# Two stages of a two-layer network in one block: experts, then the state-space scan

### What is the reference?

```python
x = ln(x + attention(x)); x = ln(x + masked_cross_attention(x, ctx))
x = ln(x + experts(x))         # third: router, softmax, top 2 of 8, silu(x@gate+b) * (x@up+b) @ down + b
x = ln(x + mamba_memory(x))    # fourth
x = ln(x + cross_attention(x, ctx)); x = ln(x + grouped_experts(x))

def mamba_block(x, ...):                      # twice, each on rmsnorm(x)
    xm, res = split(x @ in_w.T + in_b)        # u and z
    xm = silu(causal_conv_4_taps(xm) + conv_b)
    x_dbl = xm @ xp_w.T                       # rank (64), B (16), C (16)
    delta = softplus(x_dbl[..., :64] @ dt_w.T + dt_b)
    h = h * exp(delta * A) + (delta * xm) * B # scan over time, 256 x 16 states
    y = (h * C).sum() + xm * D_ssm
    return (y * silu(res)) @ out_w.T + out_b
```

### What was edited?

The two phases become one block. The experts' functions for each engine take a `guest`, which is called after (on GpSimd before) each step and places the state-space stage's preparation between the steps. The step numbers run over both groups, 0 to 31. The PSUM tiles of both stages share the banks, and every first use waits for the host stage's last use. The second half of the B and C buffers and `x1` are placed where the experts' tiles were; the second experts' weights (3 MB), loaded at the start of the kernel before, are fetched after the second pair's rows.

```diff
-def moe_phase(nc, phases, x, weights, split_weights, const, grouped, out=None, stored=None):
+def experts(nc, stack, phases, x, weights, split_weights, const, grouped, out=None, stored=None):
...
+    def sync(sp):
+        clear(sp, retired)
...
+                guest(STEPS * g + k)          # PE, ACT, DVE: after a step; POOL: before it
...
         x_parts(0, 0)                         # ACT
+        guest(-1)
         exp_logits(0)
...
-                            if k == 7:
+                    if k == (7 if grouped else 6):
                                 norm(g - 1, 1 - slot)
...
+    TURN, LAST_STEP = 25, 31
...
+    def sync(sp):
+        for dst, src in ((w_tap[:], streams["s_taps"].partition_broadcast(128)), ...):
+            sp.dma_start(dst, src).then_inc(taps_in, 16)
...
+            if g == 1:
+                sp.wait_ge(x_ready, B)
...
+            if g == 1:
+                later["weights"].fetch(sp)
...
     # TensorE
-                pe.wait_ge(d_ok, 2)
-                pe.wait_ge(zeroed, 4)
-                spare = y_ps[:].rearrange("p h (b t) -> p (h b) t", b=G)
-                turn_x(0)
-                keep_warm(nc, const, spare, 6)
-                project_u(0)
-                project_z(0)
-                keep_warm(nc, const, spare, 8)
+        def lead(step):
+            if step == TURN:
+                weights.wait(pe)
+                turn_x(0)
+            if step == LAST_STEP:
+                project_u(0)
+                project_z(0)
+        yield lead
                 project_bc(0, 0)
-                keep_warm(nc, const, spare, 2)
                 project_delta(0)
                 turn_x(1)
                 project_u(1)
                 project_z(1)
...
     # ScalarE
+        def prepare():
+            weights.wait(act)
+            act.wait_ge(taps_in, 64)
+            nc.scalar.activation(neg_a[:]..., w["a_log"][:], ACT.Exp).then_inc(a_exp, 1)
             ...                               # the 7 activations of ln_gamma and memory
+            nc.scalar.mul(neg_a[:], neg_a[:], -1.0).then_inc(a_ok, 1)
+        def lead(step):
+            if step == -1:
+                prepare()
+            if step == TURN - 2:
+                squares(0)
+            if step == TURN - 1:
+                act.wait_ge(half_ok, 1)
+                act.wait_ge(zeroed, 3)
+                scale_x(0)
+            if step == TURN + 1:
                 copy_x(0)
+            if step == TURN + 2:
                 squares(1)
+        yield lead
+        act.wait_ge(u_bias_ok, 4)
                 copy_u(0)
                 copy_z(0, 0)
                 silus(0, 0)                   # for pair 0 without the table load behind it
                 copy_bc(0)
                 scale_x(1)
+        nc.scalar.preload_act_table_set("natural_log_exp_and_others")
                 softplus(0, 0)
                 copy_x(1)
...
     # VectorE
+        def lead(step):
+            if step == 1:
+                prepare()                     # zero_row, u_bias, d_diag, memory
+            if step == LAST_STEP:
+                ...                           # clears the decay banks
+        yield lead
                 log1p(0, 0)
                 deltas(dve, nc.vector, 0, 0)
+        scan(0, 0)
+        scan(0, 1)
...
     # GpSimd
+        def lead(step):
+            if step == -1:
+                prepare()                     # waits for the taps; memsets, w_tap x 4, early_w
+            if step == TURN - 1:
+                inverse_rms(0)
+            if step == TURN + 4:
                 inverse_rms(1)
+        yield lead
+        push(0, 0, 0)
...
+def experts_and_states(nc, em, ss):
+    with nc.Block() as block:
...
+        @block.tensor
+        def _(pe):
+            run = ss.tensor(pe)
+            em.tensor(pe, next(run))
+            next(run, None)
```

More of the change, by code:

```diff
@@ L13 @@
 from contextlib import ExitStack
+from dataclasses import dataclass
+from typing import Callable
 import numpy as np
@@ L74, in sem, with clear @@
         return sem
+def clear(sp, sems):
+    for sem in sems:
+        sp.sem_clear(sem)
 class Phases:
@@ L92, in clear_past, with no_guest @@
     def clear_past(self, sp):
-        for sem in self.past:
-            sp.sem_clear(sem)
+        clear(sp, self.past)
     def end(self):
         for stack in (self.past_stack, self.stack):
-            stack.close()
+            if stack is not None:
+                stack.close()
+@dataclass
+class Engines:
+    sync: Callable
+    tensor: Callable
+    scalar: Callable
+    vector: Callable
+    gpsimd: Callable
+@dataclass
+class Host:
+    sems: dict
+    taps_in: object
+def no_guest(step):
+    pass
 def seqs(x, first, count):
@@ L1424, in ssm_phase @@
-def ssm_phase(nc, phases, x, x1, weights, const, streams):
+    s = Scope(nc, stack, "gm" if grouped else "em", phases)
+    retired = phases.past
+    xT = s.sb("xT", [128, 2, 2, N], FP16)
+    logits = s.sb("logits", [128, G, E])
+    neg_max = s.sb("neg_max", [128, G])
+    prob = s.sb("prob", [128, G, E])
+    denom = s.sb("denom", [128, G])
+    best = s.sb("best", [128, G, E // 2])
+    ahead = s.sb("ahead", [128, G, E, E])
+    tied = s.sb("tied", [128, G, E, E])
+    rank = s.sb("rank", [128, G, E])
@@ new lines, in experts @@
+    gated, upped, activated = s.sem("gated"), s.sem("upped"), s.sem("activated")
+    hidden, hid_high_ok = s.sem("hidden"), s.sem("hid_high_ok")
+    hid_low_dve, hid_low_pool, downed = s.sem("hid_low_dve"), s.sem("hid_low_pool"), s.sem("downed")
+    biased, begun, added = s.sem("biased"), s.sem("begun"), s.sem("added")
+    stat, parts, aggr, var_ok, rstd_ok, out_ok = s.sem("stat"), s.sem("parts"), s.sem("aggr"), s.sem("var_ok"), s.sem("rstd_ok"), s.sem("out_ok")
+    POOL_LOW = tuple(k for k in range(STEPS) if k % 4 != 3)
@@ new lines, in scalar, with x_parts, exp_logits, copy_weights @@
+    def scalar(act, guest=no_guest):
+        def x_parts(g, slot):
+            act.wait_ge(x_turned, g + 1)
+            nc.scalar.copy(xT[:, slot, 0, :], front_a[:]).then_inc(x_high, 1)
+        def exp_logits(g):
+            act.wait_ge(shifted, g + 1)
+            nc.scalar.activation(prob[:], logits[:], ACT.Exp).then_inc(exped, 1)
+        def copy_weights(g):
+            act.wait_ge(w_turned, g + 1)
+            after(act, biased, g)
+            nc.scalar.copy(weight_T[:], front_a[0:E, :]).then_inc(w_copied, 1)
+        def activate(g, k):
+            n = STEPS * g + k
+            act.wait_ge(gated, n + 1)
+            after(act, hidden, n - 1)
+            bias = {} if grouped else {"bias": w["gate_b"][:, k:k + 1]}
+            nc.scalar.activation(act_gate[:, k % 2, :], gate_ps[:, k % 2, :], ACT.Silu, **bias).then_inc(activated, 1)
+        def high(g, k):
+            n = STEPS * g + k
+            act.wait_ge(hidden, n + 1)
+            after(act, downed, E * g + k // F2 - SLOTS // F2 + 1)
+            nc.scalar.copy(hid_high[:, k % SLOTS, :], hid[:, k % 4, :]).then_inc(hid_high_ok, 1)
+        def body(g, slot):
+            for k in range(STEPS):
+                if not is_at(g, 0) or k >= FIRST:
+                    activate(g, k)
+                if k >= 1:
+                    high(g, k - 1)
+                elif not is_at(g, 0):
+                    high(g - 1, STEPS - 1)
+                if not grouped and is_at(g, 0) and k == 3:
+                    copy_weights(0)
+                if not is_at(g, NG - 1):
+                    if k == NEXT_X + 1:
+                        x_parts(g + 1, 1 - slot)
+                    if k == NEXT_X + 5:
+                        exp_logits(g + 1)
+                    if not grouped and k == 15:
+                        copy_weights(g + 1)
+                guest(STEPS * g + k)
+        if not grouped:
+            weights.wait(act)
+        x_parts(0, 0)
+        guest(-1)
+        exp_logits(0)
+        for k in range(FIRST):
+            activate(0, k)
+        each_group(body)
+        high(NG - 1, STEPS - 1)
@@ new lines, in gpsimd, with low, inverse_deviation, body @@
+    def gpsimd(pool, guest=no_guest):
+        def low(g, k):
+            pool.wait_ge(hid_high_ok, STEPS * g + k + 1)
+            nc.gpsimd.tensor_tensor(hid_low[:, k % SLOTS, :], hid[:, k % 4, :], hid_high[:, k % SLOTS, :], ALU.subtract).then_inc(hid_low_pool, 1)
+        def inverse_deviation(g):
+            pool.wait_ge(aggr, g + 1)
+            after(pool, out_ok, G * g)
+            nc.gpsimd.tensor_tensor(rstd[:], mv[:, :, 1], const["eps"][:, 0:G], ALU.add).then_inc(var_ok, 1)
+            pool.wait_ge(var_ok, g + 1)
+            nc.gpsimd.tensor_tensor(rstd[:], rstd[:], const["minus_half"][:, 0:G], ALU.pow).then_inc(rstd_ok, 1)
+        def body(g, slot):
+            for k in range(STEPS):
+                guest(STEPS * g + k)
+                if not grouped and k == 5 and not is_at(g, 0):
+                    inverse_deviation(g - 1)
+                if k in POOL_LOW:
+                    low(g, k)
```

(208 more changed lines are left out.)

1677 lines of the change are left out of this document (746 added, 931 removed).

### What does the profiler show before the change?

How to read it: one execution, slowest core, us unless ns; L and a number is a source line. 1 busy time by engine, 2 the same in 40 slices (tenths; PEclk the granted TensorE clock), 3 DMA queues, 4 the chain that set the end, 5 groups by cost and what they waited for, 6 DMA issues and landing times. The chain is left out here.

```text
span 738.9 us, 12152 instructions; the slowest of 8 cores (732.3 to 738.9 us)
## 1 busy us (share of the span) xinstructions
PE 565.1 (76%) x4043; PEld 369.5 (50%) x4043; DVE 552.9 (75%) x994; ACT 403.1 (55%) x969; POOL 393.6 (53%) x350
## 2 busy tenths in 40 slices
PE   3799966379795666887878778775755799969895
PEld 1355644236464334555656555644544456635563
DVE  2566966666687048999999999999994657857886
ACT  2566722146363558767676767654321667527552
POOL 3455423323253247968797878767633454404352
PEclk9699987679899887889999999998896799979999
DMA  7770000000000072462607061715000000000000
GB/s 171 215 217 2 2 1 1 0 0 2 1 1 4 26 226 78 156 136 95 223 8 228 15 215 27 204 39 192 0 1 18 1 2 2 3 1 1 1 16 15
DMA packets 20240, 47.02 MB, mean 64 GB/s; under 512 B 6579, under 2 KB 9476, under 8 KB 19410
## 3 DMA queue, kind: packets, MB, share of 16 engines
q1 hardware_dynamic: 20178, 46.25, 21.4%
HBM read 45.46 MB, written 0.79 MB: 63 GB/s over the span
## 5 line engine op out<-in xcount | busy, mean ns | idle before, releaser
L1943 DVE TENSOR_TENSOR_SCAN ss_state_ps<-ss_decay_ps,ss_push 128x512 f32<-128x512 f32 x128 | 150.8, 1218 | 18.8 <-ACT ss_decay_ps L1821 10.5
L2069 POOL TENSOR_TENSOR ss_push<-ss_b_all,ss_drive 128x1024 f32<-128x1024 f32 x64 | 150.7, 2356 | 21.8 <-DVE ss_drive L1541 21.1
L1821 ACT ACTIVATE ss_decay_ps<-ss_delta,ss_neg_a 128x254 f32<-128x254 f32 x256 | 107.6, 463 | 45.1 <-DVE ss_state_ps L1943 42.0
L1954 DVE TENSOR_TENSOR ss_part<-ss_state_ps,ss_c_all 128x1024 f32<-128x1024 f32 x64 | 78.4, 1224 | 2.2
L1632 PE MATMUL ss_y_ps<-ss_folded_part,w_first_ident 128*128 128x256 f32 x128 | 48.2, 462 | 37.4 <-POOL ss_folded_part L2081 37.3
L1636 PE MATMUL ss_y_ps<-ss_part,w_first_ident 128*128 128x256 f32 x256 | 76.8, 429 | 0.0
L2081 POOL TENSOR_TENSOR ss_folded_part<-ss_part 128x256 f32<-128x256 f32 x64 | 46.9, 732 | 47.1 <-DVE ss_part L1954 47.1
L1636 PEld LDWEIGHTS ss_y_ps<-ss_part,w_first_ident 128*128 128x128 f32 x256 | 56.8, 222 | 10.2
L1402 POOL TENSOR_TENSOR em_hid_low<-em_hid,em_hid_high 128x512 f16<-128x512 f32 x24 | 27.7, 1157 | 52.1 <-ACT em_hid_high L1165 51.8
L1402 POOL TENSOR_TENSOR gm_hid_low<-gm_hid,gm_hid_high 128x512 f16<-128x512 f32 x24 | 27.8, 1160 | 42.9 <-ACT gm_hid_high L1165 42.4
L1632 PEld LDWEIGHTS ss_y_ps<-ss_folded_part,w_first_ident 128*128 128x128 f32 x128 | 23.7, 217 | 53.0 <-POOL ss_folded_part L2081 48.7
(11 more groups left out here) (448 smaller groups left out, 1566.3 us busy)
## 6 DMA issues: line engine op xcount, KB each, us to landing
ss_b_all<-bc_dram SPq DMA_DIRECT2D x32, 512.0 KB, 10.0
ss_c_all<-bc_dram SPq DMA_DIRECT2D x32, 512.0 KB, 10.3
w_moe_d_gate<-d_gate SPq DMA_DIRECT2D x1, 1024.0 KB
w_moe_d_up<-d_up SPq DMA_DIRECT2D x1, 1024.0 KB
w_moe_d_down<-d_down SPq DMA_DIRECT2D x1, 1024.0 KB
w_moe_e_gate<-e_gate SPq DMA_DIRECT2D x1, 1024.0 KB, 6.6
w_moe_e_up<-e_up SPq DMA_DIRECT2D x1, 1024.0 KB, 9.4
w_moe_e_down<-e_down SPq DMA_DIRECT2D x1, 1024.0 KB, 11.4
```

The source lines that it names most:

```text
L1821: last = nc.scalar.activation(seq(decay_at(n)[:, i, :]), seq(delta[:, slot, h, :]), ACT.Exp, scale=neg_a[:, h, CH * c + i:CH * c + i + 1])
L1943: nc.vector.tensor_tensor_scan(flat(state_ps[:, n % SLOTS]), flat(decay_at(n)), flat(push_all[:, n % PUSHES]), 0.0, ALU.mult, ALU.add).the ...
L1954: nc.vector.tensor_tensor(part[:, first:first + 2], state_ps[:], rows, ALU.mult).then_inc(weighted, 1)
L2069: nc.gpsimd.tensor_tensor(push_all[:, first:first + 2], rows, drive[:, slot].unsqueeze(2).to_broadcast([128, 2, CH, N]), ALU.mult).then_in ...
```

### What were the times without the change?

| | before |
|---|---|
| median of 3 runs | 740.51 us |
| profiled execution: its own time, its span | 740.72 us, 738.9 us |
| busy share: TensorE, VectorE, ScalarE, GpSimd | 76%, 75%, 55%, 53% |
| SyncE's drain in the experts' block (after its clears) | 152.7 us |
| the state-space block starts (first tap load issued) | 238.84 us |
| first exp of the router, first silu of the experts | 153.6 us, 155.2 us |

### What was expected?

The prediction took the kernel, between the last expert product and the first scan, to be bound by latency, not an engine. 18.3 us gained, less 5.6 and about 3 paid, was put at about 9.5 net: 731 us, range 723 to 739.

### What happened to the run time?

The edit saved 1.7% of the run time.

The changed kernel took 727.91 us (median of 9 runs) against 741.1 us before (median of 10): ratio 0.9825, 95% interval 0.981 to 0.9839, so 1.75% faster and 13.2 us less. The forecast was 731 us, with 0.78 on a change within 2%. Executions disturbed by a lower clock of a whole die are left out of the ratio.

The account below looks back on a forecast made before the run.

Parts of the forecast that it names:

- The chain: Between last expert product and first scan: one latency chain, VectorE idle 19.6 us; only how early the first scan starts counts.
- u and z in front of the last down products: First pair's projections before the last two experts' down products: softplus at 242.6 instead of 260.9, first scan 18.3 us earlier.
- The tap wait: ScalarE's set-up waits for four tap loads before the experts' first exp: exp at about 159.2 instead of 153.63, 5.6 us lost.
- "hidden" tap loads: At the experts' start: tap wait mostly hidden, needed for a gain of over 2%: 723 us; chance of that gain 0.2.
- The steps' other burden: In the experts' steps: VectorE's set-up in the second step and squares, scales, transposes in steps 23 to 27, perhaps 3 us.
- The rival, a lower clock in the experts' steps,: Set-up stalls every experts' step, TensorE's clock falls, some 20 us lost: 744 us, still within 2%; no chance of its own.

### Why was the prediction right?

The time is inside the forecast range (723 to 739 us) and on the forecast side; 9.5 us were forecast and 13.2 measured. Its own terms (18.3 us gained, 5.6 and 3 paid) add up to 9.7. Point by point, with the first scan as the measure (270.70 us before, 257.81 after on the slowest cores):

- **The chain was named rightly.** The forecast said that nothing but the start of the first scan counts, as one chain of latencies leads to it while VectorE is idle. The first scan came 12.9 us earlier and the end 13.2; the scans took 277.6 us before and 278.2 after, from the first to the start of the last. As the only measure it is too narrow, though: another version took the same time although its first scan came 5.1 us later than in the change, counted from the cast of the experts' transposed x at the start of their stage (below).
- **u and z in front of the last down products** were to bring the softplus and the first scan 18.3 us nearer. From the last silu of the experts to the first scan the kernel gained 19.0 us (43.4 to 24.4). With the two projections alone put back behind the down products the kernel took 734.7 us, and its median core (the median over the runs of the median of the eight spans) 4.3 us more than with the change.
- **The tap wait**, ScalarE's wait for four small loads ahead of the experts' first exp, was priced at 5.6 us up to that exp and measured 5.0. (The forecast's own terms, loads issued at 152.7, 3.9 us to land and 2.4 of activations, give 159.0 and not 159.2, so 5.4.) It was taken to be paid in full, and "hidden" tap loads to be worth 723 us. That step failed: with ScalarE's wait alone taken away the exp came 4.6 us earlier, the first scan only 2.7 earlier and on six of eight cores, and the time was 729.9 us, no gain that can be told. In the trace 1.7 of the 1.9 us that were lost before the last silu lie in one small addition on VectorE that lasted 2.58 us instead of 0.84 while GpSimd was at work (seven cores; on the eighth it was the product behind it, 2.67 us). That this delay is what ate the gain is read from the trace and not tried.
- **The steps' other burden** was mis-sized: 3 us for VectorE's set-up and steps 23 to 27, measured 1.8 on the slowest cores. The medians of the cores give 2.4, and 1.0 of it is there too in a version with both stages in one block and nothing of the second between the steps of the first, so it is not all due to what the forecast named. Two more parts had not been in the sum: the slowest core came to the experts 0.7 us earlier, for which no cause is shown, and 0.3 us were gained behind the first scan. With 0.7 us more on the lead-in, 1.8 us less paid (6.8 instead of 8.6), 0.7 and 0.3 that is the 3.5 us that lie between 9.7 and 13.2.
- **The rival, a lower clock in the experts' steps,** didn't decide. On the slowest cores the granted clock was 0.80 between 156 and 166 us where it was 0.88 before, and 1.00 in both from 166 to 176. On the other cores it fell further, from 0.92 to 1.00 down to 0.66 to 0.83, but the two with 0.66 took 74.8 and 75.1 us from the first exp to the last silu, no more than the 75.4 to 75.5 of the rest.

**The main cause of the measured outcome** is that the first pair's lead-in no longer stands behind the experts: its norm, transposes and u and z projections are done on the first group's output while the experts are still at work, by a TensorE at the full clock, and one table load is left between the last silu and the first scan, where three were. That stretch fell from 43.4 to 24.4 us; 6.8 us are paid for it in the experts' steps, and the first scan comes 12.9 us earlier.

The measured time could also be had without hiding preparation between the experts' steps. With both stages in one block and nothing at all between the steps the kernel took 741.8 us, no less than before; with 32 filler products added on TensorE, and a wait in front of them for the experts' last sum, it took 728.35 us, the time of the change (727.91). It has the same table loads as the version without fillers, so they don't decide that. With the first pair made to wait for all sequences the kernel without fillers took 745.65 us, and its first scan came 4.2 to 5.3 us later. What the change places between the steps brings another 5.1 us at the first scan against the version with fillers (107.2 against 112.3 us behind the experts' transposed x), and 0.4 us of the time: on the typical core 1.2 us of the 5.1 are left by the last gate product of the kernel. About 2 us of it go during the scans: the distance from the first to the last scan grows from 276.2 to 278.2 us, with 11.3 instead of 9.2 us of VectorE waiting for ScalarE's decays. Another 1.9 go from the last scan to the silu of the last gate product (174.4 against 176.3 us), in code that is the same in both. Neither loss is shown to come from the placement: in the version whose first pair waits for all sequences the first to the last scan take 275.0 us on five cores and 278.3 to 278.4 on three.

The prediction missed this part. It gave the filler products that the change takes out no part in the sum. That cost nothing here, since the down products of the experts run around the projections and the granted clock was 1.00 from 235 to 245 us; with the same lead-in in a place of its own their absence cost 4.1 us at the first scan, and that version gained no time at all. The profile of before showed the signs, behind the barrier and 9.6 us without a product (core 7, busy us of PE, PEld, DVE, ACT, POOL, then the granted clock, DMA share, GB/s):

```profile
241.00:246.00 5.00, 3.17 (x8) 1.18 (x8) 0.45 (x1) 3.56 (x15) 4.07 (x7) 0.50 0.11 37
```

The Trainium skill, "TensorE: Matmul & The Clock Gate", section "What's actually happening", says that the engine's slow state is the default, that activity releases it, and that there are two states, 1.2 and 2.4 GHz. These traces show both: 0.50 behind 5.5 us without a product, 1.00 with fillers in their place. They also show a level between, and there the measurement decides: 0.81 in six of seven stretches of 10 us in a row (165 to 235 us) on a core of the version with nothing between the steps. The Trainium skill, "ScalarE: Activation LUTs", section "What ACT_TABLE_LOAD costs", gives 1283 ns for a table load; each took 1.28 us here. It gives 2.66 us for a whole switch with its drain; here the load started 0.02 us behind the activation ahead of it and the next one 0.01 us behind the load, so the measurement decides: 1.3 us.

Open remains why the kernel without fillers lost more behind the scans than before them (it ran on another chip than the version with fillers, though the kernel before took 741.9 us on both chips), and how much of the difference between the slowest and the median core is chance: it was 1.9 us for the change, 3.5 before, 5.3 without the tap wait and 7.5 without fillers.

### What carries over to other kernels?

Before work is woven into another stage's steps, try the plain version first: put both stages in one block, let the next stage start on the output that is ready, and keep TensorE busy with fillers while it waits. Here that gave all of the time and cost 1 us in the steps, where the weaving costs 7. When a change takes filler products out, look whether TensorE stands idle ahead of the products on the critical chain, and read the granted clock of what follows.

### What did the hardware show that was not expected?

A VectorE instruction on 4 columns can last as long as GpSimd's work beside it: 2.58 us for a `tensor_scalar` that took 0.17 us elsewhere, its end 0.03 us behind that of GpSimd's two subtractions. Seven of eight cores showed it when the tap wait was taken away. In the changed kernel the same instruction lasted 0.83 to 0.84 us on all eight cores, again with its end 0.03 us behind GpSimd's subtraction. It was not tried by itself, so the cause is only argued.

Thirty-two filler products of 512 columns at 0.22 us apiece moved the first scan that they stand in front of by 4.1 us, by keeping TensorE at 1.00 of its clock. The time of the kernel fell by 13.5 us with them; what the other 9.4 come from is open.

Two cores of the version with nothing between the steps had a granted clock of 0.81 through most of the experts' steps, neither half nor full, and took 8 us more for them than the other six.
